# Local scores ahead of the next step's difference and half scores on TensorE

### What does this kernel compute?

```python
scores = jnp.einsum('bhqd,bhkd->bhqk', q, k) / math.sqrt(dh)
scores = jnp.exp(scores - jnp.max(scores, axis=-1, keepdims=True))
mask = (d <= half - 1) & (d >= -half)          # d = j - i, half = 32
scores = jnp.where(mask, scores, 0.0)
weights = jax.nn.softmax(scores, axis=-1)
out = jnp.einsum('bhqk,bhkd->bhqd', weights, v)
...
x = _layernorm(x + _L0_attn_ref(x, Wq, Wk, Wv, Wo))
```

### What does the change do?

In each step, the loop over the two window halves moves from behind the jobs to the front of the step, ahead of the difference and half products of step s+1. The exponentials on ScalarE keep their steps.

```diff
                 for s in range(STEPS):
+                    for half in (0, 1):
+                        for w, o, hh in late(b, g, s, WIN_LAGS[half]):
+                            window_scores(w, o, hh, half)
                     if cur:
 
                         if s == 0:
...
                         for j, kind, i in jobs(b, g, s, part):
                             if kind != "d" and (part < 2 or kind == "S"):
                                 job(b, g, j, kind, i, part)
-                    for half in (0, 1):
-                        for w, o, hh in late(b, g, s, WIN_LAGS[half]):
-                            window_scores(w, o, hh, half)
                     for w, o, hh in late(b, g, s, TURN_LAG):
                         turn(GH * w + hh)
```

### Where does the old version spend its time?

The page is one execution under the profiler, slowest core; times in us unless marked ns, Lnnn a source line. Parts: engine busy times, 40 slices in busy tenths (PEclk is TensorE's granted clock), DMA queues, the critical chain, the costliest instruction groups (busy, mean ns, idle before and its releaser), DMA issues. The chain is left out here.

```text
span 2046.5 us, 49487 instructions
## 1 busy us (share of the span) xinstructions
PE 1793.4 (88%) x16304; PEld 1336.0 (65%) x16304; DVE 1600.2 (78%) x4371; ACT 1342.7 (66%) x2643; POOL 904.6 (44%) x1338
## 2 busy tenths in 40 slices
PE   3989999999999999999999626878888699999997
PEld 2546556565565565655655526777787589999997
DVE  2788998988979979889899536878886477777775
ACT  2798898888888888888887315756664244344342
POOL 4323433566555645655556552000303755555411
PEclk9999999999999999999999658999999799999999
DMA  6443536446455464465453639788874333333211
GB/s 215 125 121 97 162 107 178 134 123 176 148 135 162 133 182 131 148 177 159 118 145 116 170 108 291 252 245 298 274 236 154 105 92 96 91 96 95 84 39 39
DMA packets 207317, 304.84 MB, mean 149 GB/s; under 512 B 48429, under 2 KB 108890, under 8 KB 207066
## 3 DMA queue, kind: packets, MB, share of 16 engines
q1 hardware_dynamic: 157322, 195.73, 32.6%
q0 software_dynamic: 29440, 68.98, 11.8%
q10 hardware_dynamic: 20304, 36.97, 4.9%
HBM read 104.16 MB, written 115.87 MB: 108 GB/s over the span
## 5 line engine op out<-in xcount | busy, mean ns | idle before, releaser
L1487 DVE CUSTOM_DVE_ANT_0 above<-p_half,above 128x512 f32<-128x512 f32 x1024 | 679.6, 683 | 101.7 <-ACT above L1171 78.0
L1171 ACT ACTIVATE above<-p_diff 128x512 f32<-128x512 f32 x1024 | 593.6, 600 | 88.5 <-PE p_diff L1047 86.1
L1047 PE MATMUL p_diff<-d_stack,q_stack 96*128 96x512 bf16 x1024 | 392.3, 386 | 32.3 <-ACT above L1171 16.6
L1051 PE MATMUL p_half<-k_stack,q_stack 96*128 96x512 bf16 x1024 | 388.2, 382 | 21.5 <-DVE row_max L1487 20.2
L1809 POOL DMA_INDIRECT raw<-sorted_y,slot x192 | 207.1, 1079 | 352.8 <-DMA sorted_y<-y_tile 297.7
L222 POOL DMA_INDIRECT sorted_x<-y,slot x192 | 199.2, 1037 | 95.8 <-issue 48.9
L2056 ACT ACTIVATE pt_hi<-p_one 128x512 fp32r<-128x512 f32 x128 | 69.5, 595 | 245.2 <-PE p_one L1932 245.2
L1192 ACT ACTIVATE w_win<-p_win 128x512 f32<-128x512 f32 x256 | 153.9, 601 | 49.1 <-PE p_win L1072 43.9
L1047 PEld LDWEIGHTS p_diff<-d_stack,q_stack 96*128 96x128 bf16 x1024 | 98.4, 97 | 113.2 <-ACT above L1171 50.9
L1200 ACT ACTIVATE w_win<-w_win 128x512 f32<-128x512 f32 x256 | 163.2, 638 | 0.2
L1051 PEld LDWEIGHTS p_half<-k_stack,q_stack 96*128 96x128 bf16 x1024 | 100.6, 99 | 95.2 <-DVE row_max L1487 76.0
(11 more groups left out here) (277 smaller groups left out, 4825.6 us busy)
## 6 DMA issues: line engine op xcount, KB each, us to landing
sorted_x<-zeros SPq DMA_DIRECT2D x141, 256.0 KB, 3.1
x_tile<-sorted_x SPq DMA_DIRECT2D x141, 256.0 KB, 4.4
sorted_y<-y_tile ACTq DMA_DIRECT2D x141, 256.0 KB, 3.8
q_stack<-q_parts SPq DMA_DIRECT2D x256, 96.0 KB, 2.4
k_stack<-k_parts SPq DMA_DIRECT2D x256, 96.0 KB, 2.4
d_stack<-d_parts SPq DMA_DIRECT2D x256, 48.0 KB, 2.0
v_win<-v_tiles POOLq DMA_DIRECT2D x16, 544.0 KB, 5.9
v_win<-v_tiles POOLq DMA_DIRECT2D x32, 272.0 KB, 7.0
```

The source lines that it names most:

```text
L1047: nc.tensor.matmul(p_diff[s % 2][:], qs, d_stack[0:SPLIT_ROWS, h, :], start=True, stop=True).then_inc(s_diff, 1)
L1051: nc.tensor.matmul(p_half[s % 3][:], qs, k_stack[0:SPLIT_ROWS, h, HALO + S // 2:HALO + S], start=True, stop=True).then_inc(s_half, 1)
L1171: nc.scalar.activation(above[:, s % 4], p_diff[s % 2][:], ACT.Relu).then_inc(s_above, 1)
L1487: nc.vector.tensor_tensor_reduce(out=above[:, s % 4], in0=p_half[s % 3][:], in1=above[:, s % 4], scale=1.0, scalar=-3.0e38, op0=ALU.add, o ...
```

### What were the times without the change?

| | |
|---|---|
| median of 3 executions | 2045.04 us (2045.0 to 2048.31) |
| the profiled execution: its own time, its span | 2048.31 us, 2046.5 us |
| TensorE busy | 1793.4 us (88%) |
| VectorE busy | 1600.2 us (78%) |
| ScalarE busy | 1342.7 us (66%) |
| GpSimd busy | 904.6 us (44%) |
| mean granted TensorE clock | 0.964 |

### What was predicted before the run?

The prediction took TensorE to be close to its limit in the first layer (busy 188.2 of 200 us). It added 28 us of exposed bank waits and subtracted 12 us of filled waits: 2045 + 28 - 12 = 2061 us, range 2030 to 2092.

### Did it help?

The kernel now needs 1.6% more time.

| | before | after |
|---|---|---|
| median | 2047.34 us (2042.51 to 2054.18, 8 runs) | 2081.39 us (2076.0 to 2086.04, 8 runs) |
| profiled execution: its own time, its span | 2048.31, 2046.5 us | 2076.5, 2074.7 us |

The change makes the kernel slower: ratio 1.0161, 95% interval 1.014 to 1.0182, or about 33 us. The direction was forecast; the time is inside the stated range (2030 to 2092), but the forecast was +16 us, and twice that was measured.

What follows compares the result with a forecast made beforehand.

Steps and rivals of the forecast that it cites:

- TensorE's order sets the time, with nothing added or removed: First layer, 600 to 800 us: TensorE near its limit, busy 188.2 of 200 us; the change only reorders its products.
- Loss where the block waits for VectorE to read the bank: First-half window blocks after 64 maxima transposes and 26 node blocks: up to 0.44 us exposed each, counted as 28 us.
- Nothing lost at the blocks that find the bank free, and 12 us gained by them: Window steps in the first layer: blocks fill TensorE's waits, some 28 us gained, of which perhaps 12 stay.
- The waits were filled: TensorE's waits before half products (31.0 us per 400) and difference products (11.2 us): a quarter filled by blocks in window steps.
- The strongest way to the other side: Row-maximum waits before window blocks filled whole, exposed m_rest wait short: near 2030 us; faster by over 0.2% given 0.22.
- 28 - 12: First layer: 28 us loss from exposed bank waits, less 12 us kept gain from filled TensorE waits.
- the first term: First-half blocks after maxima transposes or node scores: 28 us loss from the exposed wait for the bank.
- the second: Window steps of the first layer: 12 us gain kept from blocks filling TensorE's waits.

### Why the prediction had the direction right and half the size

The main cause: the block of local scores, about 0.5 us of TensorE, stood behind the next step's difference product and now stands ahead of it. That product feeds the chain ScalarE (`above`), then VectorE (row maximum), and now starts 0.44 to 1.06 us later in the step, latest where the block itself must wait until VectorE has read what the bank held before. The kernel's time rose by 1.61% (33 us). Divided by the starts of the row maxima, 32.5 us of the loss are found in the first layer's trace, and 23.0 of these lie in the three steps around the blocks that wait for the bank: 14.0 us after transposes of the maxima and 9.0 us after node scores. Two runs show the mechanism. With the blocks put between the difference and the half product the loss was 0.63% (13 us), and nothing of it was left at those places. With the blocks in front and the bank released without waiting for VectorE after the maxima (two parts of the maximum left out), the move cost 21 us instead of 33, and the 14.0 us fell to 0.5. The other 9.5 us lie at blocks that wait for nobody.

Point by point:

- **TensorE's order sets the time, with nothing added or removed: held.** The instruction counts are equal (16304 matmuls). That the stretch from 600 to 800 us is close to TensorE's limit was read from 188 of 200 us busy, and that row carries less than it was given. After the change the same stretch has 185.8 us busy and fewer instructions in it (1944 against 1995 matmuls), and over the span TensorE is busy for longer, 1803.1 against 1793.4 us, for the same products. The Trainium skill, Perfetto Trace Analysis, Identifying the Most-Contended Engine, says that the busy share of the matmuls isn't a good measure of how close TensorE is to its roofline, because they are pipelined; it looks at the arithmetic done and at the weight loads instead. By that rule there was more room than 188 of 200 says: the weight loads are busy 65% of the span before and 64% after. The trace agrees, in that the matmuls' share hardly moved (94% and 93% of the stretch) while the loop became slower.
- **Loss where the block waits for VectorE to read the bank, forecast as 28 us at 90 blocks: a real mechanism, of about this size.** The trace has 23.0 us there, and TensorE's idle time before the first product of a block rose by 24.3 us (17.4 to 41.7; 13.0 with the bank free early after the maxima). With only the blocks after a transpose of the maxima in front the kernel was 0.82% slower (17 us), and with the bank free early after the maxima the cost of the move fell by about 12 us.
- **Nothing lost at the blocks that find the bank free, and 12 us gained by them: the step that failed.** The prediction said that the products behind a block would be late for ScalarE and VectorE, but counted that only against the gain, as the reason why 12 of 28 us stay. It was more than the gain. With only the 128 second-half blocks in front, which never wait for VectorE, the kernel was 0.65% slower (13 us), where the prediction's account has a gain. With all blocks in front the trace has 9.5 us of loss at the blocks that wait for nobody.
- **The waits were filled, but nothing came of it.** The weight loads' wait for the row maximum before a half product fell from 76.0 to 42.3 us. But their wait for ScalarE before a difference product rose from 50.9 to 83.2 us. Of 33.7 us gained 32.3 were given back in the same loop: a block put in a wait of TensorE also stands ahead of the product that lets ScalarE go on.
- **The strongest way to the other side**, that most such waits stand before window blocks and are filled for good, while the wait for the bank is short, isn't how it went: filling them gained nothing at the end, and the wait for the bank cost some 23 us.

In the terms of the sum, 28 - 12 became some 23 for the bank's wait and some 10 of loss, instead of a gain, for the rest. The forecast of +16 us had the sign from the first term, and missed the size by the second.

What stays open: why a second-half block costs something ahead of the half product even when the difference product is in front of it (with the blocks between the two products, what is left of the loss lies in the five of every eight steps around these blocks; VectorE waits 28.6 us for half products in that kernel, 18.5 us before the change). The split by blocks rests on one trace of each kernel. The wait after node scores was not taken away by a run of its own, so its 9 us are read from traces alone. And with only the second-half blocks in front these lose 15.1 us in the trace, with all in front 6.6 us: how the two halves act on each other wasn't tried.

### What carries over to other kernels?

In a loop in which one engine feeds two others through two or three banks, don't put work ahead of the product that starts the longest chain if that work may itself have to wait: the product then waits along, even where a wait of the first engine is filled by it. A wait that is filled counts as a gain only if what stood behind it isn't the next link; look up in the waits who waits for that product before any gain is booked. And a bank that is shared with a small reader can be harmless in one order (releasing it earlier changed the kernel before by 0.08%, within noise) and dear in another (about 12 us by the run with the earlier release, after the maxima alone).

### What did the runs show of the hardware?

Nothing of the chip itself came unexpected. The granted TensorE clock was 0.964 and 0.962 of full speed over the span in the two kernels, and 1.00, the 2.4 GHz level, from 600 to 800 us in both, where the waits had changed already; there the clock doesn't explain the difference. One reading of the records is worth keeping: equal instructions have a larger busy time where the order is worse, 593.6 against 606.9 us for the same 1024 ReLUs (600 and 609 ns each). For TensorE it is less clear (1793.4 against 1803.1 us), as the kernel before with the bank free early, which is as fast, has 1798.8 us. A rise of busy time is therefore no proof of more work.
